# Layer-norm scaling of later rows moved from VectorE to GpSimd in a gated cross-attention and ternary FFN kernel

## The diff under test

From group 2 on, the normalisation of x runs on GpSimd: in odd groups between the split of the first batch and that of the second, in even groups behind both. VectorE keeps the moments and the reciprocal. The deviation on ScalarE of the odd groups' successors moves from the head of the odd stage into the even stage. Groups 0 and 1 stay on VectorE. The second half of Wq is sent when x of group 0 has landed; x(3), x(5), x(7) are sent ahead of a key load; the first half of Wq is rounded in two pieces; loads of x1, o and the last FFN weights are put in another order.

```diff
             load_x(0, 0)
             load_x(0, 1)
-            for n in range(2):
-                eng.dma_start(raw(n), wqT[n, :, :, :]).then_inc(pw_in[n], 16)
+            eng.dma_start(raw(0), wqT[0, :, :, :]).then_inc(pw_in[0], 16)
+            for u in range(2):
+                eng.wait_ge(x_in[u], 16)
+            eng.dma_start(raw(1), wqT[1, :, :, :]).then_inc(pw_in[1], 16)
             load_x(1, 0)
             load_x(1, 1)
...
             load_w(3)
-            load_k(1, 1)
             load_x(3, 0)
             load_x(3, 1)
+            load_k(1, 1)
...
+            load_x1(2)
             load_w(21)
-            for i in range(2, PAIRS - 1):
-                load_o(i, 0)
-                load_o(i, 1)
-                load_x1(i)
-                if i % 2 == 1:
-                    load_w(22 + i // 4)
-            load_x1(PAIRS - 1)
+            load_o(2, 0)
+            load_o(2, 1)
+            load_x1(3)
...
+            load_x1(PAIRS - 1)
+            load_w(23)
...
(GpSimd)
+            def normalise(n):
+                eng.wait_ge(rstd_ok, n + 2)
+                for u in range(2):
+                    eng.tensor_scalar(xb[:, u, :], xb[:, u, :], mv[:, u, 0:1], rstd[:, u:u + 1],
+                                      ALU.subtract, ALU.mult).then_inc(xn_ok[u], 1)
+
             eng.wait_ge(pw_in[0], 16)
-            eng.tensor_scalar(wsp[0][HI][:, :, EARLY], raw(0), 1.0, 0.0, ALU.mult, ALU.add).then_inc(wq0_hi, 1)
+            for c in (slice(0, 2), slice(2, DC)):
+                eng.tensor_scalar(wsp[0][HI][:, c, EARLY], raw(0)[:, c, :], 1.0, 0.0, ALU.mult, ALU.add).then_inc(wq0_hi, 1)
...
             for g in range(GROUPS):
-                for u in range(2):
-                    split(g, u)
+                split(g, 0)
+                if g % 2 == 1 and g + 2 < GROUPS:
+                    normalise(g + 2)
+                split(g, 1)
+                if g % 2 == 0 and g + 2 < GROUPS:
+                    normalise(g + 2)
...
(ScalarE, even, then odd)
                 v(g + 1, 0)
+                if s < SUPER - 1:
+                    std_of(g + 3)
                 o(g, 1)
...
                 g = 2 * s + 1
-                if s < SUPER - 1:
-                    std_of(g + 2)
                 exp(g, 0)
...
(VectorE)
                 for u in range(2):
                     dve.wait_ge(bn_ok, 2 * n + u + 1)
+                    dve.wait_ge(xn_ok[u], n)
                     V.bn_aggr(mv[:, u, :], bn[:, u, :]).then_inc(mv_ok, 1)
 
-            def normalise(n):
+            def inverse(n):
                 dve.wait_ge(std_ok, n + 2)
                 V.reciprocal(rstd[:, :], std[:, :]).then_inc(rstd_ok, 1)
+
+            def second_rows():
+                n = 1
+                stats(n)
+                inverse(n)
                 dve.wait_ge(rstd_ok, n + 2)
...
                 if s < SUPER - 1:
                     stats(g + 3)
                 v(g + 1, 0)
+                if s < SUPER - 1:
+                    inverse(g + 3)
...
                 g = 2 * s + 1
-                if s < SUPER - 1:
-                    normalise(g + 2)
                 rowmaxima(g, 0)
...
-            normalise(4)
+            inverse(4)
```

More of the change, by code:

```diff
@@ L291, in _ @@
             load_w(9)
-            load_k(3, 1)
             load_x(5, 0)
             load_x(5, 1)
+            load_k(3, 1)
             load_w(10)
@@ L313, in _ @@
             load_w(14)
-            load_k(5, 1)
             load_x(7, 0)
             load_x(7, 1)
+            load_k(5, 1)
             store_o(4, 0)
@@ L364, in _ @@
             store_o(7, 1)
+            load_x1(2)
             load_w(21)
-            for i in range(2, PAIRS - 1):
-                load_o(i, 0)
-                load_o(i, 1)
-                load_x1(i)
-                if i % 2 == 1:
-                    load_w(22 + i // 4)
-            load_x1(PAIRS - 1)
+            load_o(2, 0)
+            load_o(2, 1)
+            load_x1(3)
+            load_o(3, 0)
+            load_o(3, 1)
+            load_x1(4)
+            load_o(4, 0)
+            load_o(4, 1)
+            load_w(22)
+            load_o(5, 0)
+            load_o(5, 1)
+            load_x1(5)
             for u in range(2):
@@ L812, in weight @@
                 if n == 0:
-                    dve.wait_ge(wq0_hi, 1)
+                    dve.wait_ge(wq0_hi, 2)
                 else:
@@ L911, in _ @@
             weight(0)
-            stats(1)
-            normalise(1)
+            second_rows()
             first_q(0, 0)
@@ L926, in _ @@
             magnitudes(0)
-            normalise(2)
+            inverse(2)
             qk(0, 6)
@@ L950, in _ @@
             qk(2, 3)
-            normalise(6)
+            inverse(6)
             dve.wait_ge(sum_mm, 2)
@@ L1154, in first_q @@
                         if n == 0:
-                            pe.wait_ge((wq0_hi, wq1_hi)[i], 1)
+                            if i == 1:
+                                pe.wait_ge(wq1_hi, 1)
                             for s in xT_hi:
@@ L1163, in first_q @@
                     for c in range(DC):
+                        if i + e + n == 0 and c % 2 == 0:
+                            pe.wait_ge(wq0_hi, 1 + c // 2)
                         ins = nc.tensor.matmul(dst, wsp[0][a][:, c, o * P:(o + 1) * P], xT[b][:, c, 0:2 * TQ],
```

## The program it belongs to

```python
def xattn(x, mask, k_cache, v_cache, wq, wk, wv, wo):
    q, k_new, v_new = (jnp.einsum('bsd,ed->bse', x, w) for w in (wq, wk, wv))
    k = jnp.concatenate([k_cache, k_new], axis=1)
    v = jnp.concatenate([v_cache, v_new], axis=1)
    attn = softmax(jnp.einsum('bqd,bkd->bqk', q, k) / sqrt(512))
    return jnp.einsum('bqd,ed->bqe', jnp.einsum('bqk,bkd->bqd', attn, v), wo)

def ffn(x, w1, w2, w3):                    # hidden size 1408
    h = silu(bitlinear(x, w1)) * bitlinear(x, w3)
    return bitlinear(h, w2)                # act_quant(x) times weight_quant(w)

x = x + tanh(g_xattn) * xattn(layernorm(x), mask, ctx, ctx, wq, wk, wv, wo)
x = x + tanh(g_ffn) * ffn(layernorm(x), w1, w2, w3)
```

## Where the time went without the edit

| what | value |
|---|---|
| time, median of 3 (lowest to highest) | 404.83 us (404.69 to 407.92) |
| profiled execution: time, span | 408.5 us, 406.7 us |
| mean granted TensorE clock | 0.992 |
| TensorE busy | 381.7 us, 94% of the span |
| VectorE busy | 242.1 us, 60% |
| ScalarE busy | 191.5 us, 47% |
| GpSimd busy | 211.9 us, 52% |
| TensorE busy, 18 to 50 us / 50 to 110 / 110 to 150 / 150 to 200 | 32.00 / 55.33 / 38.46 / 47.79 us |
| granted clock in these stretches | 1.00 / 0.97 / 1.00 / 0.97 |
| GpSimd busy in these stretches | 26.11 / 40.58 / 35.46 / 36.77 us |
| TensorE waiting for qT_lo of line 828, once, near 85 us | 2.3 us |
| TensorE waiting for kT_lo of line 831, once | 0.5 us |
| GpSimd scaling of 128x512 float32 in SBUF (line 465), mean of one | 697 ns |
| VectorE normalise of one xb tile 112x512 (line 790), least / median / most | 534 / 1374 / 2961 ns |

### One profiled run, no edit

How to read it: one execution, slowest core, us unless ns; L and a number is a source line. 1 busy time by engine, 2 the same in 40 slices (tenths; PEclk the granted TensorE clock), 3 DMA queues, 4 the chain that set the end, 5 groups by cost and what they waited for, 6 DMA issues and landing times.

```text
span 406.7 us, 5714 instructions
## 1 busy us (share of the span) xinstructions
PE 381.7 (94%) x1896; PEld 279.4 (69%) x1905; DVE 242.1 (60%) x481; ACT 191.5 (47%) x298; POOL 211.9 (52%) x152
## 2 busy tenths in 40 slices
PE   6999979979999999979999999999887999999985
PEld 6997758868868887758897778787643444444432
DVE  4696675363656352443113424677677988989684
ACT  3543343313443346465556554455236565563631
POOL 2658999841699933699835790002114434243310
PEclk9999998999999999998999999999999999999999
DMA  7957787762767751674845484678202444435342
GB/s 223 335 188 264 265 266 245 261 224 73 205 212 258 259 157 65 210 247 166 259 154 214 139 270 146 222 248 250 29 15 48 85 113 106 117 82 128 88 113 87
DMA packets 45738, 71.53 MB, mean 176 GB/s; under 512 B 28820, under 2 KB 28820, under 8 KB 45460
## 3 DMA queue, kind: packets, MB, share of 16 engines
q1 hardware_dynamic: 45716, 71.25, 57.1%
HBM read 57.38 MB, written 7.34 MB: 159 GB/s over the span
## 4 chain that ended last, share of the span: by engine, by line
PE 54%; DVE 19%; issue 11%; DMA 7%; ACT 6%; SPq 1%; POOL 1%; DVEq 0%; POOLq 0%; ACTq 0%
PE bank L1132 49%; DVE hid L1015 5%; DMA ot<-o_dram 4%; DVE xb L790 2%; DVE hamax L1022 2%; DMA wraw<-wqT 2%; PE bank L1221 2%; ACT hid L720 2%; PE bank L1142 1%; DVE yb L1052 1%; DVE xamax L1003 1%; ACT hid L709 1%; PE bank L1239 1%; ACT L502 1%; DMA x<-x 1%
## 5 line engine op out<-in xcount | busy, mean ns | idle before, releaser
L1132 PE MATMUL bank<-ffn_ternary,xqT 128*128 128x512 bf16 (+1 forms) x329 | 68.3, 361 | 3.5 <-DVE hid L1015 3.1
L1132 PEld LDWEIGHTS bank<-ffn_ternary,xqT 128*128 128x128 bf16 x336 | 32.7, 98 | 38.5 <-issue 4.1
L451 POOL TENSOR_TENSOR v_lo<-vraw,v_hi 125x1536 fp32r<-125x1536 f32 x16 | 56.1, 3505 | 1.3
L476 POOL TENSOR_SCALAR hq<-hid 128x768 bf16<-128x768 f32 (+1 forms) x27 | 20.8, 782 | 66.9 <-ACT hid L720 66.9
L437 POOL TENSOR_TENSOR kT_lo<-kraw,kT_hi 128x1500 fp32r<-128x1500 f32 x16 | 51.3, 3203 | 1.3
L720 ACT ACTIVATE hid<-hid,magic,hmul 128x768 f32<-128x768 f32 (+1 forms) x27 | 25.0, 970 | 44.2 <-DVE hmul L1030 44.2
L435 POOL TENSOR_SCALAR kT_hi<-kraw 128x1500 fp32r<-128x1500 f32 x16 | 23.4, 1460 | 42.5 <-PE bank L1132 38.5
L1353 PE MATMUL bank<-ffn_ternary,hqT 128*128 128x512 bf16 x152 | 35.2, 379 | 2.2 <-issue 2.2
L465 POOL TENSOR_SCALAR xc<-xc,xmul 128x512 f32<-128x512 f32 x14 | 9.8, 697 | 46.6 <-DVE xmul L1009 46.6
L1015 DVE SCALAR_TENSOR_TENSOR hid<-bank,xdq,hid 128x512 f32<-128x512 f32 (+1 forms) x42 | 28.2, 700 | 9.4 <-ACT hid L709 8.6
L449 POOL TENSOR_SCALAR v_hi<-vraw 125x1536 fp32r<-125x1536 f32 x16 | 24.0, 1498 | 15.9 <-PE bank L1132 8.9
(11 more groups left out here) (148 smaller groups left out, 909.7 us busy)
## 6 DMA issues: line engine op xcount, KB each, us to landing
ffn_raw<-wffn SPq DMA_DIRECT2D x24, 704.0 KB, 4.4
vraw<-ctx SPq DMA_DIRECT2D x16, 768.0 KB, 4.7
kraw<-ctxT SPq DMA_DIRECT2D x16, 750.0 KB, 5.0
o_dram<-ob SPq DMA_DIRECT2D x16, 224.0 KB, 4.4
ot<-o_dram SPq DMA_DIRECT2D x14, 256.0 KB, 3.3
x<-x SPq DMA_DIRECT2D x7, 512.0 KB, 4.7
out<-yb SPq DMA_DIRECT2D x14, 256.0 KB, 2.2
xb<-x SPq DMA_DIRECT2D x14, 224.0 KB, 4.8
```

The lines of the kernel that those rows point to most:

```text
L451: eng.tensor_tensor(vv[LO][0:CK, u, 0:3, :], vraw[0:CK, :, :], fr(vv[HI][0:CK, u, 0:3, :]), ALU.subtract).then_inc(v_split[u], 1)
L476: eng.tensor_scalar(hq[:, u, a], hid[:, u, a], -MAGIC, 1.0, ALU.add, ALU.mult).then_inc(hq_ok[u], 1)
L1132: ins = nc.tensor.matmul(dst, a, b, start=(n == 0), stop=(n == len(pairs) - 1))
```

## Timing with the edit

New time over old: 1.0541, so slower.

The changed kernel takes 428.01 us (median of 4, 426.62 to 428.41); the kernel before, run beside it, 406.38 us. The ratio is 1.0541, 95% interval 1.0475 to 1.0607: 5.4% slower, where 400.0 us was forecast. The profiled execution has a span of 426.6 us (406.7 before) and a mean granted TensorE clock of 0.971 (0.992 before). On GpSimd the busy time grew from 211.9 to 235.9 us.

What follows compares the result with a forecast made beforehand. TensorE was taken to set the attention half's time, its waits being what counts. Terms -1.0 - 0.3 + 2.7 + 3.3 + 0.5 + 0.5 = 5.7 us, taken as 4.8: 400.0 us, between 396.0 and 404.5.

Steps and rivals of the forecast that it cites:

- VectorE's normalise holds up the row maxima and one projection: Attention half: TensorE waits 5.7 us for exponentials in odd stages and 2.3 us for qT_lo because VectorE normalises first.
- The normalise costs GpSimd about 1.4 us for a pair: GpSimd, in odd stages just ahead of the key split: a moved normalise costs two of the table's 697 ns scalings.
- GpSimd then ends last in the odd stages: Odd stages: GpSimd's key split becomes last; ends forecast at 62.9, 123.1 and 181.0, against 60.56, 121.68 and 179.56 before.
- The first odd stage: First odd stage: GpSimd's full chain gets 1.4 + 0.9 us more, its split ending at 62.9; 1.0 us lost.
- the middle one: Middle odd stage: split ends at 123.1, perhaps half a microsecond more waiting for the deviation; no gain, -0.3 us.
- the projections: Projection stage: the 2.3 us wait goes, about 1 us of slow clock behind it, and 0.5 us for kT_lo.
- the last odd stage: Last odd stage: split ends at 181.0; 1.3 us gained plus 1.4 us of slow clock, 2.7 us in all.
- the start: Start of the kernel: the smaller first rounding gives about 0.5 us.
- the first term: First odd stage: -1.0 us in the sum, the key split ending at 62.9, 1 us later than before.
- The worst term: Last odd stage: 2.7 us gained, 1.3 us from the earlier start and 1.4 us of slow clock.
- the slow clock gone: Last odd stage: the lowered clock after the wait, 1.4 us on the next twelve products, was counted as gained.
- the strongest way to be slower: Start: Wq's second half 2.3 us late, GpSimd delays 1.5 us per odd stage: 409.3 us; slower by over 1% 0.08.

## Review

### Why the prediction was wrong

The forecast was 400.0 us (396.0 to 404.5); measured were 428.0, against 406.4 for the kernel before. Two causes make the difference of 21.6 us, and they add. The larger is the form of the scaling on GpSimd, which the forecast had priced at a third: with subtract as its first operation a tile of 112x512 takes 2.08 us. With the same values computed as (add, mult) it takes 0.77 us, and the kernel 417.4 us in place of 428.0. The smaller is one load: the last FFN weight block was sent behind everything else. With that load alone moved forward the kernel took 421.3 us; with the whole order of the last loads as before, 419.7. With both undone it took 407.4 us, ratio to before 1.0019 (0.9988 to 1.0051), so even then the forecast gain of 4.8 us was not there.

Point by point:

1. *VectorE's normalise holds up the row maxima and one projection; take it away and 5.7 and 2.3 us of waiting go.* The waits went: that for the exponentials is gone, that for qT_lo fell from 2.3 to 0.5 us. But in two of the three odd stages the wait for the exponentials was mostly not the normalise's own. With the scaling put back on VectorE, ahead of the row maxima as before, and the deviation left in the even stage, TensorE waited 0.4 us each in the middle and the last one, where it had waited 1.1 and 2.2, and the clock stayed up. What had held the row maxima there was that the normalise began late: in the kernel before, VectorE stood 3.8 and 4.2 us for the deviation, with mean and variance long ready. The kernel with the early deviation was no faster for it (attention half 252.8 us, 251.6 before), since 2.8 us of waiting for pT_lo came and the wait for qT_lo was 4.2 us.

2. *The normalise costs GpSimd about 1.4 us for a pair, two of the 697 ns scalings.* This is the step that failed. The price came from a row of the same engine and type and nearly the same shape (128x512), but of other operations (mult, add). The pair took 4.14 us. Twelve scalings cost 24.9 us of GpSimd, and ten test scalings in an idle stretch showed what sets it: 1.93 to 2.08 us with subtract as first operation, 0.62 to 0.77 us without, whatever the scalars. The Trainium skill (GPSIMD Engine Reference, section "4.1 Engine selection") calls one-input operations "roughly line-rate"; the rows agree for mult and add (0.62 to 0.77 us, where VectorE's normalise of such a tile takes 0.53 at least), and not for subtract.

3. *GpSimd then ends last in the odd stages.* The mechanism was right, the size was not. TensorE waited 14.1 us there (5.2, 4.5 and 4.5), as two pairs at 4.14 us stand ahead of the first odd stage's key split and one ahead of each of the others. In addition transposes waited 2.3 us for the rows themselves. Slow clock followed each wait: the twelve products behind the three waits for the key split took 5.2, 4.5 and 4.3 us, at a granted clock of 0.50, 0.62 and 0.64, where 2.66 is undisturbed. All this put the end of the attention half from 251.6 to 264.2 us; with the (add, mult) form it is at 252.5.

4. *The order of the last loads was given no term.* This is the second step that failed. With the old order back the changed kernel took 419.7 us, 8.3 less. The last FFN weight block was sent at 297.0 us, 20 us later than before, of which the attention half's shift explains 12.6. ScalarE, whose list has the rounding ahead of the oT_hi copies, stood 5.9 us, TensorE 5.3 us, and twenty-four products behind it took 8.1 us, at a granted clock of 0.69, where 5.6 is usual. The diff showed this move, and the profile page has 4.4 us from issue to landing for these blocks: enough to ask who needs the last one next.

5. *With the right price, would 400 us have been right?* No. The kernel with both causes undone shows what the forecast described, and it takes 407.4 us, no gain. GpSimd had been the second latest: the new keys were split at 60.56 us where the scores began at 61.86, so 1.3 us were to be had there (1.3 and 2.8 in the later odd stages), and the pair of scalings takes 1.5 us even as (add, mult). In all odd stages TensorE still waits for GpSimd, 7.2 us (3.3, 2.0 and 2.0), more than the 5.7 us it had waited for the exponentials. The forecast had seen that GpSimd would end last there, and its terms can be held against the times of the same products in the two traces. The first odd stage lost 1.1 us (1.0 forecast), the middle one 0.9 (0.3), the projections gained 3.0 (3.8), the last odd stage 0.6 (2.7), the start nothing (0.5): 1.6 us in place of 5.7. That the first term fits is luck: its scores began 2.4 us later, and 1.3 us came back since the clock stayed up. The worst term is the last odd stage's. The scaling there first waited 0.6 us for the reciprocal, and the forecast had the slow clock gone although a wait remained: twelve products behind a wait of 2.0 us took 4.12 us (granted clock 0.66), as slow as before (4.04). The clock does not go by the length of the wait alone: behind the 3.3 us of the first odd stage twelve products took 2.91 us at a granted clock of 1.00.

6. *The start gains 0.5 us, or loses 2.3 in the strongest way to be slower.* Neither: the products that wait for the last part of Wq begin at 13.78 us, 13.75 before. The rounding in two pieces is earlier, and the 0.9 us wait for it is gone, but the wait for the low part behind it grew from 0.3 to 1.2 us.

What remains open: why subtract is slow on GpSimd. The runs show which operation costs, and not what the engine does in it. Nor was the kernel run with the scaling on VectorE, the early deviation and the last loads as before. With the changed loads it took 415.1 us; less the 8.3 us of the loads that gives an estimate of 407 us, no better than the kernel before.

### What to carry to other kernels

Take the price of a moved operation from a row with the same engine and the same operations, not only the same shape; where there is none, a few copies of it in an idle stretch of the kernel give it. An operation may move only to an engine that has slack just where it is put. An engine that ends 1.3 us ahead of the one that everybody waits for has 1.3 us to give, whatever its mean busy share (52% here), and pairs of 1.5 us already ate the gain. Before an operation is moved off the chain of waits, ask what it had waited for itself: here the late deviation, more than the normalise behind it, made the wait for the exponentials in two stages of three. In an in-order list of loads, each load that moves back needs its consumer looked up, and what stands behind that consumer in its engine's list.

### What the runs showed of the hardware

On GpSimd a tensor_scalar on 112x512 float32 takes 0.62 us with two numbers, 0.77 with two pointer scalars, and about 1.3 us more if its first operation is subtract. A tensor_scalar on 128x512 with mult, add and one pointer takes 0.69.

VectorE's tensor_scalar from SBUF to SBUF can stand still until GpSimd's operation ends, even when it is tiny. With the (add, mult) form and the last loads as before, the negation of 112x2 numbers took 2.01 us on VectorE and ended with GpSimd's subtraction (52.50 + 3.51 = 56.01 us); VectorE first, then GpSimd:

```profile
54.03 2.01 DVE L803 TENSOR_SCALAR nmean<-mv 112x2 f32<-112x2 f32 x1
```

```profile
52.50 3.51 POOL L454 TENSOR_TENSOR v_lo<-vraw,v_hi 125x1536 fp32r<-125x1536 f32 x1
```

The Trainium skill (SBUF — State Buffer, section "SBUF: two separate sides") describes the pair of ports that the two engines share as "an exclusive lock, not a bandwidth split"; these rows agree. The five other negations from 30 us on, 0.71 to 1.27 us long, end within 0.03 us of a GpSimd operation too. Not every small operation is held: the scaling of 112x1 row maxima, also a tensor_scalar from SBUF to SBUF, took 0.15 to 0.16 us each time, as at 126.07 us in the middle of GpSimd's 3.50 us subtraction from 123.90 on. The stretched normalise of before fits with the holding, 3.23 us for two tiles where two undisturbed ones take 1.1. Put back on VectorE the twelve scalings took 0.55 us at least and 2.12 us in the mean, which fits as well, though no run tests it by itself.
